# Preparing the next batch's attention input in earlier slots: division in two slots, rounding one slot sooner, shift two slots sooner

### What does this kernel compute?

```python
def _div_clamp_fp8(x, scale):
    y = jnp.clip(x.astype(jnp.float32) / scale, -FP8_MAX, FP8_MAX)
    y = y.astype(jnp.bfloat16).astype(jnp.float32)
    return _fp8_roundtrip(y)
...
ln_out = _ln(hidden_states, ln_w, ln_b)
q = _fp8_linear_pertensor(ln_out, wq, wq_scale, q_in_scale)    # k, v, qx alike
...
core = _gqa(q, k, v)
xout = _gqa(qx, kx, vx)
catq = _div_clamp_fp8(concat([core, xout]), proj_smooth)
x = x + einsum(catq, wproj) * (proj_in_scale * proj_w_scale)
x = x + ffn(layernorm(x))        # router, top 2 of 8 experts
```

### Which lines change?

ScalarE makes the eight divided pieces as four in slot 2 and four in slot 3, where it made three, three and two in slots 2, 3 and 4. VectorE clips, masks and scales in slot 4 instead of slot 5, and adds in slot 5 instead of slot 7. The last subtraction stays in slot 7 (versions for q, k, v) and slot 1 of the next batch (the cross version). The operations, their sizes and the data are the same.

```diff
-X_STAT, X_NORM, X_T, X_QUANT, X_CORE, X_CROSS = 0, 1, 1, 5, 7, 1
-X_PARTS = {2: (0, 3), 3: (3, 6), 4: (6, 8)}
+X_STAT, X_NORM, X_T, X_QUANT, X_SHIFT, X_CORE, X_CROSS = 0, 1, 1, 4, 5, 7, 1
+X_PARTS = {2: (0, 4), 3: (4, 8)}
...
                 if u == X_QUANT:
                     input_rounded(b + 1)
-                if u == X_CORE:
+                if u == X_SHIFT:
                     input_shifted(b + 1)
```

### What does the profiler show before the change?

One profiled execution on the slowest core, in us unless ns is written; L12 is line 12 of the kernel. 1 busy time (PEld: TensorE's weight loads), 2 busy tenths in 40 slices (PEclk: granted clock), 3 DMA queues, 4 the chain that ended last, 5 costly groups with the idle time before them and its releaser, 6 DMA issues.

```text
span 1040.5 us, 22893 instructions
## 1 busy us (share of the span) xinstructions
PE 921.8 (89%) x6344; PEld 691.6 (66%) x6345; DVE 876.4 (84%) x2284; ACT 830.8 (80%) x2270; POOL 571.9 (55%) x491
## 2 busy tenths in 40 slices
PE   1569999999999999999999999999998738899990
PEld 0247787778787777777787877777777614555550
DVE  6999999998999999999989999999989888333334
ACT  4689999999898989999998989899988466334340
POOL 3665565666666565656666565756565228632321
PEclk9789999999999999999999999999999959999996
DMA  9600030000000000000000000000006757777768
GB/s 350 269 1 1 4 150 2 16 11 5 11 5 10 5 15 0 15 0 15 10 5 10 5 10 5 15 0 15 0 32 186 183 145 141 155 161 166 159 146 267
DMA packets 93736, 70.28 MB, mean 68 GB/s; under 512 B 65680, under 2 KB 87952, under 8 KB 91888
## 3 DMA queue, kind: packets, MB, share of 16 engines
q1 hardware_dynamic: 83584, 54.26, 19.2%
q0 software_dynamic: 3408, 9.34, 3.1%
q10 hardware_dynamic: 6704, 6.20, 2.1%
HBM read 43.01 MB, written 15.53 MB: 56 GB/s over the span
## 4 chain that ended last, share of the span: by engine, by line
PE 50%; issue 20%; POOL 14%; DVE 9%; DMA 4%; ACT 1%; SPq 1%; POOLq 0%; ACTq 0%; DVEq 0%
PE ps_qkv L367 8%; PE ps_s L349 6%; POOL sfac L945 6%; PE ps_o L411 6%; PE ps_y L399 6%; PE ps_qkv L1110 5%; PE ps_pT L386 3%; PE ps_qT L426 3%; POOL rows L901 3%; POOL pp L937 3%; PE ps_qT L1110 2%; PE ps_s L1123 2%; PE ps_o L1123 2%; PE ps_pT L1110 2%; PE ps_qkv L377 2%
## 5 line engine op out<-in xcount | busy, mean ns | idle before, releaser
L945 POOL TENSOR_TENSOR sfac<-svar,neghalf 128x6 f32<-128x6 f32 x128 | 253.5, 1981 | 179.4 <-DVE svar L751 179.4
L367 PE MATMUL ps_qkv<-w_parts,xsq 128*128 128x512 f16 (+1 forms) x1024 | 194.5, 335 | 23.3 <-DVE w_parts L604 16.9
L532 ACT ACTIVATE pp<-ps_s,nmax 128x128 f32<-128x128 f32 x512 | 185.0, 402 | 17.4 <-DVE nmax L734 14.2
L937 POOL TENSOR_TENSOR pp<-pp,rinv 128x512 f32<-128x512 f32 x128 | 133.9, 1046 | 102.1 <-DVE rinv L730 101.7
L367 PEld LDWEIGHTS ps_qkv<-w_parts,xsq 128*128 128x128 bf16 x1024 | 102.0, 100 | 81.2 <-issue 29.3
L349 PE MATMUL ps_s<-qkT 128*128 128x128 f32 x1024 | 137.0, 277 | 0.0
L399 PE MATMUL ps_y<-wp_parts,catq 128*128 128x256 f16 x1024 | 132.7, 273 | 2.4 <-DVE catq L796 2.4
L411 PE MATMUL ps_o<-pT,vv 128*128 128x256 f32 x512 | 131.7, 380 | 0.0
L560 ACT ACTIVATE qkT<-ps_qT,lnq 128x512 f32<-128x512 f32 x128 | 105.5, 824 | 27.5 <-PE ps_kT L426 27.4
L349 PEld LDWEIGHTS ps_s<-qkT 128*128 128x128 f32 x1024 | 126.1, 194 | 0.1
L756 DVE TENSOR_TENSOR work<-work,sfac 128x768 f32<-128x768 f32 x128 | 122.8, 960 | 0.0
(11 more groups left out here) (196 smaller groups left out, 1834.7 us busy)
## 6 DMA issues: line engine op xcount, KB each, us to landing
w_parts<-in_wunit SPq DMA_DIRECT2D x7, 1024.0 KB, 10.7
qkT<-rows ACTq DMA_DIRECT2D x39, 129.0 KB, 2.6
w_parts<-in_wup SPq DMA_DIRECT2D x4, 1024.0 KB, 4.8
wp_parts<-in_wpunit SPq DMA_DIRECT2D x7, 512.0 KB, 15.9
rows<-in_pads SPq DMA_DIRECT2D x8, 387.0 KB, 9.2
w_raw<-in_wup SPq DMA_DIRECT2D x3, 1024.0 KB, 6.2
ctx_raw<-in_ctxT SPq DMA_DIRECT2D x16, 128.0 KB, 2.1
w_raw<-ybuf SPq DMA_DIRECT2D x8, 256.0 KB, 4.7
```

The costliest lines, as they stand in the source:

```text
L367: last = nc.tensor.matmul(dst, xq[:, version, c, :], wt[:, u, c, lo:lo + w], start=(c == 0 and half == 0), stop=(c == KC - 1 and half == 1))
L532: last = nc.scalar.activation(pp[:, k % 2, j, :], ps_s[:, j * P:(j + 1) * P], ACT.Exp, bias=nmax[:, k % 2, j:j + 1], scale=1.0, accum_out= ...
L937: nc.gpsimd.tensor_tensor(pp[:, k % 2, :, :], pp[:, k % 2, :, :], rinv[:, k % 2, :].unsqueeze(2).to_broadcast([P, UH, P]), ALU.mult).then_ ...
L945: nc.gpsimd.tensor_tensor(sfac[:, k % 2, :], svar[:, :], neghalf[:, :], ALU.pow).then_inc(s.fac, 1)
```

### What were the times without the change?

| what | value |
|---|---|
| time before, median of 3 runs | 1040.32 us (1039.34 to 1042.93) |
| profiled execution's own time | 1042.44 us |
| its span in the profile | 1040.5 us |
| TensorE busy | 921.8 us (89%) |
| VectorE (DVE) busy | 876.4 us (84%) |
| ScalarE (ACT) busy | 830.8 us (80%) |
| GpSimd (POOL) busy | 571.9 us (55%) |
| mean granted TensorE clock | 0.97 |

### What was predicted before the run?

The bound was a loop per batch through the matrix engine, VectorE (nmax of slot 4 to svar of slot 7) and GpSimd's sends; 13 x 0.49 = 6.4 us, less a little, on top of before gave 1046.3 us, range 1042.5 to 1049.5.

### Did it help?

Change in run time: +0.46%.

The changed kernel takes 1046.03 us (median of 7 runs, 1044.81 to 1047.18) against 1041.09 us before (7 runs): ratio 1.0046, 95% interval 1.0034 to 1.0058. It is slower, by 4.9 us. In a second series (10 runs, against 26 of the kernel before) it took 1045.42 us against 1041.97 us, 3.5 us more, ratio 1.0036 (1.0025 to 1.0047).

What follows compares the result with a forecast made beforehand.

Steps and rivals of the forecast that it cites:

- 13 batches times 0.49 us for the earlier shift: Batches with both sends and a next input: each pays 0.49 us for the shift ahead of svar, 6.4 us in all.
- the rounding is neutral: VectorE, slot 5 to slot 4: both places lie between nmax of slot 4 and svar of slot 7, so no cost there.
- the matrix engine's delay of about half a microsecond: Rounding delays slot 5 by about 1.1 us, costing the matrix engine perhaps 0.5 us, inside 1.17 us of slack.
- the shift pays 0.49 us: VectorE, slot 7 to slot 5, ahead of svar: the step from ym to ya takes 0.81 us against 0.32 us without.
- the foreseen small gain behind svar: GpSimd's sends, now beside other VectorE work, might run shorter and take a little off the 6.4 us; no size given.
- run without a gap from nmax of slot 4 on: VectorE waits 1.03 us for scores at nmax of slot 4, then runs without a gap until after slot 0.
- The slot 0 wait for pp behind GpSimd's sends closes the loop: Matrix engine's transposes in slot 0 wait 1.17 us per batch for pp, which starts 5.07 us after sfac began.
- the division costs nothing: ScalarE has one division more in slots 2 and 3, two fewer in slot 4, where its results have slack.

### Why the time was right and half of the reasons were not

The forecast was 1046.3 us (1042.5 to 1049.5), slower; measured were 1046.03 and, in a second series, 1045.42 us. The direction and the total held. The sum behind it, 13 batches times 0.49 us for the earlier shift, did not.

**Main cause.** The loss has two parts that the traces show: 1.8 us in the steady batches, 12 periods of 0.15 us more, and 1.7 us in the drain behind the last batch, where the matrix engine ran at half clock. The loop behind the period is this: the matrix engine's transposes of slot 0 wait 1.17 us for pp, the probabilities that GpSimd scales; pp stands in GpSimd's queue behind two row sends and sfac, the scale factors, and sfac needs svar, the variances of slot 7, from VectorE. The 0.15 us are 0.29 us lost by the earlier rounding less some 0.14 us gained by the earlier shift. With division and rounding moved and the shift left in slot 7, the batch period is 48.07 us; with the division alone moved it is 47.78 us, as before. So the rounding in slot 4 costs 0.29 us per batch.

The three operations of the rounding delay rinv of slot 5, the reciprocals that GpSimd's pp needs, by 1.14 us: it comes 1.93 us after the start of slot 5's scores, against 0.79 us before. The weight load for the matrix engine's transposes then waits 0.56 us for pp. The scores of slot 6 begin 6.25 us after those of slot 5 instead of 5.97 us, 0.28 us later, and VectorE's nmax of slot 6, the maximum of each row of scores, needs these scores. The matrix engine before, then after the change:

```profile
354.09 1.06 PE L349 MATMUL ps_s<-qkT 128*128 128x128 f32 x8
...
357.14 0.60 PE L386 MATMUL ps_pT<-ident,pp 128*128 128x128 f32 x4
...
360.06 1.06 PE L349 MATMUL ps_s<-qkT 128*128 128x128 f32 x8
```

```profile
355.02 1.06 PE L349 MATMUL ps_s<-qkT 128*128 128x128 f32 x8
...
358.30 0.66 PE L386 MATMUL ps_pT<-ident,pp 128*128 128x128 f32 x4
...
361.27 1.06 PE L349 MATMUL ps_s<-qkT 128*128 128x128 f32 x8
```

From scores to transposes it is 3.28 us; before it was 3.05 us. So 0.23 of the 0.28 us lie at the transposes that wait for pp:

```profile
358.30 0.42 PEld L386 LDWEIGHTS ps_pT<-ident,pp 128*128 128x128 f32 x4 [0.56 <-POOL pp L937]
```

But pp is not the only late input. The rounding also delays nmax of slot 5 and, behind it, `work`, VectorE's scaled projections, which the matrix engine needs a little later in the same slot. After the change `work` ends at 360.30 us and the weight load behind the wait for it starts at 360.35 us; before, 0.64 us lay between them.

```profile
359.35 0.95 DVE L756 TENSOR_TENSOR work<-work,sfac 128x768 f32<-128x768 f32 x1
```

```profile
360.35 0.10 PEld L336 LDWEIGHTS ps_kT<-member,upper 128*128 128x128 bf16 x1
```

Where this load visibly waited for `work` (1.19 us, with the rounding put behind rinv of slot 5) it also began 0.05 us after `work` had ended. By these rows an on-time pp would have gained the matrix engine almost nothing: it would have met `work` instead. The rounding's price is shown; that pp alone carries it is not.

**The step that failed: "the rounding is neutral".** The prediction said that both of its places lie between nmax of slot 4 and svar of slot 7, so only the sum of VectorE's work counts there, and that the matrix engine's delay of about half a microsecond would vanish in its 1.17 us of slack at slot 0. The delay was foreseen. But slack at slot 0 is no use to slot 6: the delayed engine first has to deliver the scores of slot 6 to the very VectorE chain that sets when slot 0's wait ends. Nor did VectorE's sum set the pace there: already before the change its nmax began 1.10 us after the start of that slot's scores in slots 5, 6 and 7 alike (355.19 against 354.09 us in slot 5), so the matrix engine led from slot to slot, VectorE being 0.1 to 0.2 us ahead of it. A delay is free only if it meets no consumer on the critical chain before it meets the slack.

**The second step that failed: "the shift pays 0.49 us".** Ahead of svar of slot 7 it does pay when VectorE has no wait there: moved alone, to slot 6, it lengthened the way from nmax of slot 4 to svar of slot 7 by 0.39 us and the period by 0.26 us, with 1045.15 us against 1041.97 us. In the changed kernel it stands in slot 5, behind which the rounding makes VectorE wait for the scores of slot 6, 0.53 us when the shift is left in slot 7. From nmax of slot 4 to nmax of slot 6 it is 12.14 us with the shift there and 12.14 us without. So its price is zero, and the foreseen small gain behind svar is all that is left: from svar to pp 5.19 us instead of 5.33 us with the shift in slot 7. This makes the period 47.92 us instead of 48.07 us: given the rounding's place, the early shift shortens the period.

**The gaps that were overlooked.** VectorE was said to run without a gap from nmax of slot 4 on. Between rinv and nmax of slot 5 there were 0.31 us from start to start, against 0.09 us after the change; 0.22 us of the rounding's delay fell into this gap. Smaller ones stood ahead of nmax of slots 6 and 7 (0.18 and 0.20 us).

**What was not foreseen at all.** The 12 periods lose 1.8 us, and the forecast's 13 batches were to lose 6.4. A further 1.7 us came from the drain behind the last batch: after a wait of 2.69 us, as long as before, the matrix engine was granted about half its clock for a few microseconds, in both profiles of the changed kernel and not in the one before. With most of that wait filled by useless transposes, the clock stayed at 1.00 there, 1.0 us of the drain came back, and the kernel took 1044.05 us against 1041.93 us. So the idle engine was needed for the drop, and the drop is part of the loss; the idle wait alone does not explain it, as other kernels here had the same wait and kept the clock.

**What was right.** The slot 0 wait for pp behind GpSimd's sends closes the loop, the division costs nothing (1043.19 us alone, within the uncertainty of before, 47.78 us per batch), and svar of slot 7 is on that loop.

**What stays open.** The two parts make 3.5 us, and the timed medians differ by 4.9 and 3.5 us; the setup and the expert stage behind the drain differ from profile to profile by more than what is left (over all kernels the first of the full periods opens between 179.9 and 183.6 us, and 207.4 to 209.6 us follow the drain), so a remainder can't be placed. The kernel with the shift left in slot 7 took 1047.81 us, 2.3 us more than its longer periods explain. The prediction's total was met in part by chance: one cause too large, another missing. A run with the rounding put right behind rinv of slot 5, where pp is on time, took 1057.15 us, since the rounding's mask then ran beside GpSimd's pp (1.15 us instead of 0.43) and the matrix engine waited 1.19 us for `work`; it could not tell what an on-time pp alone is worth. Why the same wait lowered the clock in one kernel and not in another is open too.

### What carries over to other kernels?

Work moved within one engine's stretch of the critical chain is not neutral because the stretch keeps its total: what stands ahead of an operation that another engine waits for delays that engine, and the delay returns at the next operation that needs its result. Follow each delay to its first consumer before counting it against slack further on, and look for the second input that comes just as late. And a time that comes out as forecast doesn't prove the sum: the batch period, read from one operation per batch to a hundredth of a microsecond, tells causes apart that the total can't. The operation it is read from must keep its place within the batch.

### What did the runs show of the hardware?

The same wait of 2.69 us in the drain was followed by a stretch at a lower clock in some kernels (the changed one twice, drain 31.54 and 31.55 us; the one with the shift in slot 6, 31.38 us; the one with the rounding behind rinv of slot 5, 31.43 us) and not in others (before 29.86 us, the division alone 29.87 us, the shift left in slot 7 29.87 us). In the changed kernel the granted clock was 0.50 from 809 to 811 us, the lower of its two levels (1.2 instead of 2.4 GHz), and the four matrix products took 1.71 us against 0.86 us. These kernels differ in when the wait falls; what decides is not shown. The Trainium skill ("TensorE: Matmul & The Clock Gate", "Part 1: The HAM clock gate") says that the throttled state is the default and that activity releases it; the run with the engine kept busy fits this, with 1.00 instead of 0.57.

A VectorE mask of 1024 two-byte elements per partition took 1.15 us beside GpSimd's pp and 0.43 us without it, and pp itself 1.13 us instead of 1.04 us. The Trainium skill ("SBUF — State Buffer", "Who interferes with whom") says that the two engines share a pair of ports, that a tensor_scalar such as this mask can run in a mode that takes the pair, and that whichever issues second is then blocked until the other is done. The trace fits that roughly: the mask began 0.26 us after pp and ended 0.28 us after pp's end, where a full block and then its own 0.43 us would have ended it 0.43 us after.
